# Graph attention: groups of four heads, half the exponentials behind the transposes, and the attention output scaled

### What is the reference?

```python
# x (8, 1024, 256) f32; adj (1024, 1024) of zeros and ones; 8 heads of HD = 32
h = jnp.maximum(_layernorm(x, axis=-1), 0.0)
q = (h @ Wq + bq).reshape(b, n, H, HD)
k = (h @ Wk + bk).reshape(b, n, H, HD)
v = (h @ Wv + bv).reshape(b, n, H, HD)
scores = jnp.einsum('bqhd,bkhd->bhqk', q, k) / jnp.sqrt(jnp.float32(HD))
scores = scores + (1.0 - adj)[None, None, :, :] * -1000000000.0
attn = jax.nn.softmax(scores, axis=-1)
out = jnp.einsum('bhqk,bkhd->bqhd', attn, v).reshape(b, n, d)
return x + out @ Wo + bo
```

### Which lines change?

- The order of units in a batch turns: four heads of one query tile follow each other (a group), then the next tile. `probs_t` holds the transposed columns of two groups.
- Heads 0 and 2 of a group (EARLY) take the exponential before the transposes, as before. For heads 1 and 3 (LATE) GpSimd subtracts the row minimum, the shifted scores are transposed, and ScalarE takes the exponential while it moves them from PSUM.
- ScalarE alone evacuates all transposes, 1,024 columns in one instruction. The six small PSUM banks become two pairs `work`, used in the order 0, 1, 1, 0; projections use `work[0]`, attention uses `work[1]`.
- Probabilities aren't divided. Row sums of the EARLY heads come from the exponential, those of the LATE heads from three additions on GpSimd and a matmul with ones. TensorE puts all sums beside the attention output, and VectorE takes their reciprocal and multiplies.
- Attention of a group is 32 matmuls of 128 columns, four strips side by side; each strip is now one head, so the head sums and `parts` go.
- Projections are no longer cut in halves; each group has one, in a new PREP list.

```diff
+    EARLY = (0, 2)
+    LATE = (1, 3)
+        WORK_OF = (0, 1, 1, 0)
-            return u // (HALVES * CU), u // CU % HALVES, u // QT % HG, u % QT
+            return u // (HALVES * CU), u // CU % HALVES, u % HG, u // HG % QT
...
-            def attend(b, n, i):
-                for t in range(QT):
-                    mm = pe.matmul(parts[t * HD:(t + 1) * HD, :], v_sb[g][:, i * QT + t, j * HD:(j + 1) * HD],
-                                   probs_t[:, j % 2, i * QT + t, :], start=(i == 0), stop=(i == 1))
+            def attend(b, n):
+                wait_for(pe, block_taken, U * b + HG * (n + 1))
+                for t in range(TILES):
+                    for j in range(HG):
+                        pe.matmul(work[1][j * HD:(j + 1) * HD, 0, 0:P], v_sb[g][:, t, j * HD:(j + 1) * HD],
+                                  probs_t[:, n % 2 * HG + j, :, t, :], start=(t == 0), stop=(t == TILES - 1))
+                wait_for(pe, sums_added, len(LATE) * (GROUPS * b + n + 1))
+                wait_for(pe, exp_ready, len(EARLY) * (GROUPS * b + n + 1))
+                for j in range(HG):
+                    if j in EARLY:
+                        mm = pe.matmul(work[1][j * HD:(j + 1) * HD, 1, 0:P],
+                                       rowsum[:, slot:slot + 1].broadcast_to([P, HD]), ident[:, :], start=True, stop=True)
+                    else:
+                        mm = pe.matmul(work[1][j * HD:(j + 1) * HD, 1, 0:P], ones[:, :],
+                                       key_sum[:, n % 2, j, :, :], start=True, stop=True)
+                mm.then_inc(attended, 1)
...
+                for n in range(GROUPS):          # TensorE
+                    wait_for(pe, block_taken, U * b + u, apart=True)
+                    transposes(b, u)
+                    score_ahead(u + AHEAD)
+                    wait_for(pe, attn_ready, GROUPS * b + n - 1, apart=True)
+                    transposes(b, u + 1)
+                    score_ahead(u + AHEAD + 1)
+                    wait_for(pe, block_taken, U * b + u + 1)
+                    for what, arg, off in work_first:
+                        prep_product(b + off, what, arg, h_bank if what == "h" else product_bank)
+                    wait_for(pe, block_taken, U * b + u + 2, apart=True)
+                    transposes(b, u + 2)
+                    score_ahead(u + AHEAD + 2)
+                    score_ahead(u + AHEAD + 3)
+                    for what, arg, off in work_first:
+                        prep_bank_free(b + off, what, arg, apart=True)
+                    transposes(b, u + 3)
+                    wait_for(pe, block_taken, U * b + u + 3)
+                    attend(b, n - 1)
...
+            def scale_attention(b, n):           # VectorE
+                wait_for(dve, attended, GROUPS * b + n + 1)
+                dve.reciprocal(sum_inv[:, :], work[1][:, 1, 0:P]).then_inc(inv_ready, 1)
+                dve.tensor_tensor(attn_t[:, n // QT, n % QT * P:(n % QT + 1) * P], work[1][:, 0, 0:P], sum_inv[:, :],
+                                  ALU.mult).then_inc(attn_ready, 1)
...
+            def take_block(b, u):                # ScalarE
+                dst = probs_t[:, u % (2 * HG), :, :, :].rearrange("p r t q -> p r (t q)")
+                if j in EARLY:
+                    act.copy(dst, work[WORK_OF[j]][:, :, :]).then_inc(block_taken, 1)
+                else:
+                    act.activation(dst, work[WORK_OF[j]][:, :, :], ACT.Exp).then_inc(block_taken, 1)
...
+                for n in range(GROUPS):
+                    take_block(b, u)
+                    take_block(b, u + 1)
+                    exponential_ahead(u + HG + EARLY[0])
+                    for what, arg, off in prep_of(n, first, last):
+                        prep_out(b + off, what, arg, h_bank if what == "h" else product_bank)
+                    take_block(b, u + 2)
+                    take_block(b, u + 3)
+                    exponential_ahead(u + HG + EARLY[1])
...
-            def divide(b, u):                    # GpSimd
+            def shift(b, u):
+                pool.tensor_scalar(ring[:, slot, :], ring[:, slot, :], rowmin[:, slot:slot + 1], -1.0,
+                                   ALU.subtract, ALU.mult).then_inc(shifted_ready, 1)
+            def add_up(b, u):
+                pool.tensor_tensor(pair_sum[:, :, :, :], of[:, :, 0:QT, :], of[:, :, QT:TILES, :],
+                                   ALU.add).then_inc(pairs_added, 1)
+                pool.tensor_tensor(quad_sum[:, :, :, :], pair_sum[:, :, 0:2, :], pair_sum[:, :, 2:4, :],
+                                   ALU.add).then_inc(quads_added, 1)
+                pool.tensor_tensor(key_sum[:, u // HG % 2, u % HG, :, :], quad_sum[:, :, 0, :], quad_sum[:, :, 1, :],
+                                   ALU.add).then_inc(sums_added, 1)
```

More of the change, by code:

```diff
@@ L47, in graph_attention @@
     U = CHUNKS * CU
+    GROUPS = U // HG
     QUARTERS = N // 256
@@ L88, in nth, with prep_of @@
         return 4 * b + NTH[what][arg]
[L90 to L101, removed]
+    def prep_of(n, first, last):
+        return [(w, a, off) for w, a, off in PREP[n]
+                if not (first and (off < 0 or off == 0 and (w, a) in FIRST) or last and off > 0)]
     def wait_for(eng, semaphore, count, apart=False):
@@ L128, in graph_attention @@
         ring = sb("ring", [P, RING, N])
-        probs_t = sb("probs_t", [P, 2, TILES, QH])
-        parts_sb = sb("parts_sb", [P, HG, QH])
-        adder = sb("adder", [P, HD])
+        probs_t = sb("probs_t", [P, 2 * HG, 2, TILES, QP])
+        pair_sum = sb("pair_sum", [P, 2, QT, QP])
+        quad_sum = sb("quad_sum", [P, 2, 2, QP])
+        key_sum = sb("key_sum", [P, 2, HG, 2, QP])
+        sum_inv = sb("sum_inv", [P, P])
+        ones = sb("ones", [P, HD])
         xh = sb("xh", [P, QUARTERS, 2, D])
         h_t = sb("h_t", [P, G, N])
-        attn_t = sb("attn_t", [P, HALVES + 1, QH])
+        attn_t = sb("attn_t", [P, CHUNKS, QH])
         res = sb("res", [P, 2, 2, D])
@@ L139, in graph_attention @@
         ident = sb("ident", [P, P])
-        rowmin, rowsum, rowinv = (sb(n, [P, RING]) for n in ("rowmin", "rowsum", "rowinv"))
+        rowmin = sb("rowmin", [P, RING])
+        rowsum = sb("rowsum", [P, SUMS])
         stats = sb("stats", [P, QUARTERS, 2, 6])
@@ L146, in graph_attention @@
         scores = [ps(f"scores_{i}", [P, N]) for i in range(2)]
[L147 to L151, removed]
+        work = [ps(f"work_{i}", [P, 2, QH]) for i in range(2)]
+        product_bank, h_bank = work[0][:, 0, :], work[0][:, 1, :]
+        first_banks = [work[i][:, r, :] for i in range(2) for r in range(2)]
+        last_banks = dict(zip(AFTER, (work[0][:, 0, :], work[0][:, 1, :])))
+        WORK_OF = (0, 1, 1, 0)
         adj_loaded = [sem(f"adj_loaded_{i}") for i in range(TILES)]
@@ L175, in graph_attention @@
         exp_ready = sem("exp_ready")
-        inv_ready = sem("inv_ready")
[L177 to L181, removed]
+        shifted_ready = sem("shifted_ready")
+        block_ready = sem("block_ready")
+        block_taken = sem("block_taken")
+        pairs_added, quads_added, sums_added = sem("pairs_added"), sem("quads_added"), sem("sums_added")
+        attended = sem("attended")
+        inv_ready = sem("inv_ready")
         attn_ready = sem("attn_ready")
@@ L324, in _, with prep_product @@
         def _(pe):
-            def prep_product(b, what, arg, i=0, count=1, bank=prep):
+            def prep_product(b, what, arg, bank):
                 if what == "h":
@@ L336, in prep_product @@
                     w = wq_sb if what == "q" else wk_sb
-                    for c in range(i * G // count, (i + 1) * G // count):
-                        mm = pe.matmul(bank[:, :], w[:, c, g * P:(g + 1) * P], h_t[:, c, half * QH:(half + 1) * QH],
+                    wait_for(pe, h_ready, nth(b, "h", 2 * half + 1))
+                    for c in range(G):
+                        mm = pe.matmul(bank, w[:, c, g * P:(g + 1) * P], h_t[:, c, half * QH:(half + 1) * QH],
                                        start=(c == 0), stop=(c == G - 1))
@@ L341, in prep_product @@
                     g, half = arg
-                    for t in range(i * QT // count, (i + 1) * QT // count):
+                    wait_for(pe, h_ready, nth(b, "h", 2 * half + 1))
+                    for t in range(QT):
                         at = half * QH + t * P
@@ L346, in prep_product @@
                                            wv_sb[:, c, g * P:(g + 1) * P], start=(c == 0), stop=(c == G - 1))
[L347 to L351, removed]
                 else:
@@ L356, in prep_product, with prep_bank_free @@
                         pe.wait_ge(wo_loaded, DMA)
-                    wait_for(pe, attn_ready, nth(b, "s", HALVES + half))
-                    for t in range(i * 2 // count, (i + 1) * 2 // count):
+                    wait_for(pe, attn_ready, GROUPS * b + QT * (HALVES + half + 1))
+                    for t in range(2):
                         at = (2 * pair + t) * P
```

(184 more changed lines are left out.)

85 lines of the change are left out of this document (27 added, 58 removed), and 9 rows, old and new, of the table PREP.

### Where does the old version spend its time?

One profiled execution on the slowest core, in us unless ns is written; L12 is line 12 of the kernel. 1 busy time (PEld: TensorE's weight loads), 2 busy tenths in 40 slices (PEclk: granted clock), 3 DMA queues, 4 the chain that ended last, 5 costly groups with the idle time before them and its releaser, 6 DMA issues.

```text
span 1258.3 us, 38971 instructions
## 1 busy us (share of the span) xinstructions
PE 1194.8 (95%) x13696; PEld 621.8 (49%) x13696; DVE 1097.4 (87%) x2346; ACT 1005.1 (80%) x1793; POOL 713.6 (57%) x651
## 2 busy tenths in 40 slices
PE   6899999999899998999989999899998999999988
PEld 4445554555445554455444555445554455544544
DVE  5798899988799888998879988899897998999995
ACT  3788788888688887888868888788787878888895
POOL 3577455674457645576445764557545575454553
PEclk9899999999899999999989999999998999999999
DMA  7541224313143131432314323153221531324201
GB/s 219 159 118 35 68 69 110 94 36 87 52 110 94 36 92 46 115 89 53 85 36 122 83 59 78 38 135 83 53 73 43 134 86 43 78 60 102 69 2 51
DMA packets 70347, 100.48 MB, mean 80 GB/s; under 512 B 10497, under 2 KB 36353, under 8 KB 70145
## 3 DMA queue, kind: packets, MB, share of 16 engines
q1 hardware_dynamic: 70144, 97.82, 29.7%
HBM read 22.28 MB, written 8.39 MB: 24 GB/s over the span
## 4 chain that ended last, share of the span: by engine, by line
PE 75%; DVE 10%; issue 8%; POOL 5%; SPq 1%; DMA 1%; DVEq 0%; ACT 0%; POOLq 0%; ACTq 0%
PE block_t L400 21%; PE scores L388 16%; PE parts L416 14%; PE prep L338 9%; PE prep L362 5%; PE prep L345 4%; DVE ring L536 4%; POOL ring L692 3%; PE prep L351 2%; DVE split L503 2%; DVE probs_t L550 2%; PE prep L332 1%; SPq L235 1%; POOL xh L215 1%; POOL res L700 1%
## 5 line engine op out<-in xcount | busy, mean ns | idle before, releaser
L692 POOL TENSOR_SCALAR ring<-ring,rowinv 128x1024 f32<-128x1024 f32 x512 | 574.3, 1124 | 511.9 <-DVE rowinv L542 499.3
L536 DVE CUSTOM_DVE_ANT_0 ring<-scores,mask 128x1024 f32<-128x1024 f32 x512 | 624.9, 1221 | 16.2 <-PE scores L388 3.7
L628 ACT ACTIVATE ring<-ring,rowmin 128x1024 f32<-128x1024 f32 x512 | 590.4, 1153 | 9.5 <-DVE rowmin L536 9.5
L400 PEld LDWEIGHTS block_t<-ident,ring 64*128 64x128 f32 x8192 | 299.4, 140 | 364.2 <-issue 357.2
L637 ACT COPY probs_t<-block_t 128x512 f32<-128x512 f32 x512 | 301.0, 588 | 207.2 <-PE block_t L400 205.4
L550 DVE COPY probs_t<-block_t 128x512 f32<-128x512 f32 x512 | 351.3, 686 | 114.3 <-PE block_t L400 109.5
L400 PE MATMUL block_t<-ident,ring 64*128 64x64 f32 x8192 | 368.8, 230 | 42.8 <-POOL ring L692 22.1
L388 PE MATMUL scores<-k,q 64*128 64x512 f32 x2048 | 370.9, 439 | 2.5 <-DVE rowmin L536 1.9
L416 PE MATMUL parts<-probs_t,v 128*32 128x512 f32 x2048 | 276.7, 613 | 0.8 <-DVE probs_t L550 0.8
L388 PEld LDWEIGHTS scores<-k,q 64*128 64x128 f32 x2048 | 161.7, 194 | 4.0 <-DVE rowmin L536 2.3
L628 ACT ACTIVATION_READ_ACCUMULATOR ring<-ring,rowmin 128x1 f32 x512 | 98.6, 193 | 0.0
(11 more groups left out here) (55 smaller groups left out, 431.4 us busy)
## 6 DMA issues: line engine op xcount, KB each, us to landing
q<-split SPq DMA_DIRECT2D x248, 128.0 KB, 2.7
k<-split SPq DMA_DIRECT2D x240, 128.0 KB, 2.8
xh<-in_x_dram SPq DMA_DIRECT2D x32, 256.0 KB, 3.6
res<-in_x_dram SPq DMA_DIRECT2D x32, 256.0 KB, 3.1
out_dram<-res SPq DMA_DIRECT2D x32, 256.0 KB, 2.1
mask<-in_adj_dram SPq DMA_DIRECT2D x8, 512.0 KB, 6.6
k<-ring SPq DMA_DIRECT2D x16, 128.0 KB, 2.8
q<-ring SPq DMA_DIRECT2D x8, 128.0 KB, 2.6
```

The lines of the kernel that those rows point to most:

```text
L400: mm = pe.transpose(block_t[r][:, t * QP:(t + 1) * QP], ring[rows, u % RING, t * P:(t + 1) * P], ident[rows, rows])
L536: dve.tensor_tensor_reduce(ring[:, slot, :], scores[u % 2][:, :], mask[:, half * QT + qt, :], 1.0, 3.4e38, ALU.add, ALU.min, rowmin[:, slo ...
L628: act.activation(ring[:, slot, :], ring[:, slot, :], ACT.Exp, bias=rowmin[:, slot:slot + 1], scale=-1.0, accum_out=rowsum[:, slot:slot + 1 ...
L692: pool.tensor_scalar(ring[:, slot, :], ring[:, slot, :], rowinv[:, slot:slot + 1], 1.0, ALU.mult, ALU.mult).then_inc(probs_ready, 1)
```

### How fast was the old version?

| | before |
|---|---|
| time, median of 3 runs | 1259.44 us (1258.87 to 1259.61) |
| profiled execution, own time | 1260.05 us |
| its span in the profile | 1258.3 us |
| PE busy | 1194.8 us, 95% |
| PEld (weight loads) busy | 621.8 us, 49% |
| DVE (VectorE) busy | 1097.4 us, 87% |
| ACT (ScalarE) busy | 1005.1 us, 80% |
| POOL (GpSimd) busy | 713.6 us, 57% |
| granted TensorE clock, mean | 0.985 of full |
| chain of waits, by engine | PE 75%, DVE 10%, issue 8%, POOL 5% |
| row sum readout behind each exponential, ACT | 193 ns |
| mask and row minimum, DVE | 1221 ns |
| evacuation of transposes by DVE, 512 columns | 686 ns |
| reciprocal of the row sums, DVE | 158 ns |
| division of a unit, POOL | 1124 ns |
| residual plus bias, two inputs of 512 columns, POOL | 1290 ns |

### Faster or slower?

The kernel now needs 41.8% more time.

The changed kernel took 1787.78 us (median of 4 runs, 1785.97 to 1788.62), beside 1259.53 us for the kernel before on the same chip: a ratio of 1.418, 95% interval 1.4155 to 1.4213. It is 528 us slower.

A forecast was written before the change was run, and what follows sets the result against it. TensorE was taken as the bound, nearly gap-free. A group of four units was to go from 9.55 us to 2.1 + 2.5 + 2.25 + 0.27 + 2.2 = 9.3 us, 128 groups giving 1229 us; likeliest 1230, range 1198 to 1285 us.

The forecast's parts named there:

- GpSimd's shifts and additions: On GpSimd, per group of four units: about 7.5 us, fitting in TensorE's 9.3 us with little room.
- Attention in 128-column pieces: On TensorE: as many columns streamed, in pieces of 128 instead of 512, counted as 2.25 us per group.
- the strongest danger: 128-column passes in 32-column strips don't overlap; attention 2.8 us per group, adding 70 us, about 1300 us; slower overall 0.28.
- No waits on TensorE: Chain exponential, reciprocal, division, transpose goes; two buffers let transposes run during reads; about 7 us of waits per batch before.
- the forecast's sum: Whole kernel: a group of four units falls from 9.55 to 9.3 us; 128 groups give back about 30 us: 1229 us.
- The relief of VectorE and ScalarE: VectorE loses each unit's copy and reciprocal; ScalarE's evacuations, each about twice 588 ns, and half the exponentials take some 8 us per group.

### Why was the prediction wrong?

The forecast was 1230 us with a chance of 0.66 for faster; measured were 1787.78 us.

**Main cause: the price of GpSimd's shift, a (subtract, multiply).** The forecast said that GpSimd's shifts and additions take about 7.5 us per group of four units and fit beside TensorE's 9.3 us. That step failed. I priced the shift by the division before it, 1124 ns, because name, shape and type are equal. The shift's operations are a subtraction and a multiplication, and they take 3704 ns. With the additions, a group so had two times 6.26 = 12.5 us of GpSimd, which became the bound, 95% busy. With the same shift written as a multiplication by -1 and an addition, and nothing else changed, it took 1123 ns and the kernel 1301.91 us: 486 of the 528 us. (This is the kernel with the fast shift below.) The slow pair put alone into the kernel before took 3703 ns there too, and raised that kernel to 2073.1 us. What of the pair is slow, the subtraction by itself or its pairing with the multiplication, is not settled: no run has a subtraction alone. The page before showed a fast addition and multiplication with constants (the mask, 1,024 columns in about 1.05 us), and the price of the slow pair too, in the row of the normalisation of x, which subtracts a column and multiplies with another:

```profile
L215 POOL TENSOR_SCALAR xh<-xh,moments,rstd 128x256 f32<-128x256 f32 x56 | 68.0, 1220 | 6.1 <-POOL rstd L686 5.7
```

1220 ns for 256 columns, more than the division's 1124 ns for 1,024.

The Trainium skill, page "GPSIMD Engine Reference", section "Engine selection", says that elementwise work with one input runs roughly at line rate on GpSimd. These traces agree for (multiply, multiply) and (multiply, add), at 1.10 ns per column beside 1.19 for VectorE's mask and minimum of the same shape, and disagree for this pair (3.62 ns per column); the measurement decides. The Trainium skill's page "Perfetto Trace Analysis", section "GPSIMD Engine Instruction", asks to time GpSimd by start-to-start spacing instead of by reported durations: here both agree, 3.67 us from the shift's start to the next addition's beside a duration of 3.70.

**Additions: priced rightly, and part of the cause.** They took 1.28 + 0.73 + 0.46 = 2.47 us per LATE unit, where the forecast's 7.5 us left about 2.6 beside the division's price. With the slow shift kept and only one small addition left the kernel took 1319.64 us. The bound was the sum of the two.

**Attention in 128-column pieces: better than forecast.** I gave it 2.25 us per group, with 0.1 to 0.2 in it for stalls between the weight loads, and named as the strongest danger that it would take 2.8. With the fast shift it took 1.76 us by starts (533.50 to 535.26), 0.028 us per load and pass. The danger was elsewhere.

**No waits on TensorE: wrong.** The forecast read about 7 us of waits per batch before, took the chain from exponential to transpose, and with it the wait before the transposes, to go, and counted 9.3 us of work per group and no waits after. In the kernel with the fast shift one group takes 9.60 us by starts (526.00 to 535.60), of which 0.83 us are idle between the work: 8.77 us of work, less than forecast, and the waits on top. The larger piece, 0.48 us, is the wait for VectorE's reciprocal and multiplication behind each attention. I had given the reciprocal no price: its only row before was of one column (158 ns), and the new one of 128 columns from PSUM takes 957 ns. With it left out the kernel with the fast shift took 1248.13 us, 54 us less, and 10 us less than the kernel before. So the reciprocal turned a small gain into the loss of 3.4% that was left beside the slow shift.

Some of the waits before were not what I took them for. TensorE stopped for 3.6 to 4.4 us at each of the five jumps back of its loop, as it does in the changed kernel. In the stretch of 153 us that I read, 3.56 of the 5.1 us of idle time before transposes were one such stop, at 491.28 us, which the profile puts down to the division. The change does nothing about it, and the forecast took it out. (By the spacing of these stops a batch took 155.4 us and not 153.) With TensorE's loop written out the kernel with the fast shift took 1286.8 us, 15 us less.

The two gains make 69 of the 73 us between the forecast's sum, 1229 us, and the 1302 us of the kernel with the fast shift. That they come so close is partly luck: attention's gain, 0.49 us per group, stands against smaller waits that no run isolated, and the two were not taken out together.

**The relief of VectorE and ScalarE: right, without worth.** Evacuations by ScalarE took 1.01 to 1.03 us, where I had twice 588 ns; ScalarE was busy for 6.8 us per group, where I had 8; and VectorE went from 87% to 70% busy with the fast shift. Neither engine's total was the bound there; the one piece of VectorE that held TensorE up was the reciprocal.

### What carries over to other kernels?

Price an instruction by a row with the same operations, not only the same name and shape. On GpSimd, by the price measured here, write a shift as multiplication and addition (x times -1 plus m), and look over the page for rows whose time per column stands out, here 4.8 ns beside 1.1. When work moves to an engine with slack, sum that engine's whole cycle per group and also ask what would happen if the new piece took three times its price. Here attention and transposes shared a pair of banks, so whatever emptied it stood in TensorE's path; a slow operation there, such as the reciprocal, needs a price of its own. Before you promise that a wait will go, look whether it returns at a fixed spacing: a stop once per loop pass is not one that a new order of the data removes.

### What did the hardware show that I had not expected?

- GpSimd's tensor-scalar with (subtract, multiply), a column and a constant, on 1,024 f32 columns took 3.70 us; with (multiply, multiply) or (multiply, add) 1.12 us at the same shape. The slow pair was seen in two kernels with different traffic.
- VectorE's reciprocal of 128 columns from PSUM took 957 ns, the multiplication behind it, also from PSUM, 291 ns.
- 64 load-and-pass pairs of attention, each pass 128 columns in a strip of 32 output rows, took 1.76 us: 28 ns a pair.
- At each jump back of TensorE's loop it stood still: 4.4 to 4.8 us in the kernel with the fast shift, 3.6 to 4.4 us in the kernel before. The granted clock was 0.83 in the 10 us behind one of them (506 to 516 us) and 0.99 in the 145 us after that; in the kernel before it was 0.50, the lower level, from 646.6 to 649.6 us, right behind another.
